# Two block programs of an image-token and attention kernel merged into one played by planned time

## The diff under test

Both parts are returned as step functions and played in one block: `play` sorts all steps of each engine by planned time (window period 403, group period 289, group start 2100) and issues them in that order. The waits that the barrier gave are written out: a group waits for the class and patch rows of its last window step, and its first use of reused memory waits for the last user. Part B's SBUF is placed from the other side (`side='right'`) over part A's, and its 8 PSUM banks are part A's by name (`BANKS`). The text rows' copy into h_tokens is four pieces at the loads (2,1), (2,2), (3,0) and (3,1). The set-up computes bias and mean products of each weight from widened vectors in one go, made on ScalarE, and the key-value weights' set-up goes ahead of the first convolution; the loads of small tables and of weights are reordered. `sum` uses strided reductions in place of additions. The diff, cut to its core:

```diff
-def order(text):
-
-    return [(name, int(k), int(lag)) for name, k, lag in (step.split('.') for step in text.split())]
-
-
-def run(engine_order, step, count):
-
-    first = min(lag for _, _, lag in engine_order)
-    final = max(lag for _, _, lag in engine_order)
-    for i in range(first, count + final):
-        for name, k, lag in engine_order:
-            if 0 <= i - lag < count:
-                step(name, i - lag, k)
+        nc.vector.tensor_tensor(self.tabs[:, 2], self.tabs[:, 2], self.rope_s[:], ALU.add).then_inc(self.S['tab_ok'], 1)
+
+
+def table(text):
+
+    return [(name, int(k), int(time)) for name, k, time in (step.split('.') for step in text.split())]
+
+
+def play(windows, window_step, groups, group_step):
+
+    turns = [(WINDOW_PERIOD * s + time, window_step, name, s, k) for s in range(STEPS) for name, k, time in windows]
+    turns += [(GROUP_START + GROUP_PERIOD * g + time, group_step, name, g, k) for g in range(GROUPS) for name, k, time in groups]
+    for _, step, name, n, k in sorted(turns, key=lambda turn: turn[0]):
+        step(name, n, k)
+
+
+def take(engine, freed, banks, semaphore, n):
+
+    seen = []
+    for bank in banks:
+        if bank in freed and freed[bank] not in seen:
+            seen.append(freed[bank])
+            engine.wait_ge(*freed[bank])
+        freed[bank] = (semaphore, n)
 
 
...
-WINDOW_PE = order("""aggT.0.2 kv.5.1 proj.0.2 xT.7.1 conv.0.0 xT.8.1 loT.0.2 conv.1.0 redT.0.1 mod.0.2 kv.6.1 q.0.1 kv.7.1
-                     xT.0.0 patT.0.2 gv.0.2 conv.2.0 kv.8.1 xT.1.0 conv.3.0 conv.4.0 conv.5.0 xT.2.0
...
+WINDOW_PE = table("""conv.0.-55 conv.1.-26 conv.2.6 xT.0.24 xT.1.41 conv.3.45 xT.2.63 conv.4.72 kv.0.90 xT.3.120 xT.4.122 conv.5.125
+                kv.1.143 kv.2.158 conv.6.172 xT.5.190 kv.3.193 conv.7.207 conv.8.225 xT.6.243 kv.4.246 kv.5.263
+                xT.7.277 kv.6.289 xT.8.324 redT.0.345 q.0.368 kv.7.395 kv.8.430 aggT.0.663 proj.0.683 loT.0.707
+                mod.0.718 patT.0.736 gv.0.738 gT.0.769 gB.0.850 ga.0.872 cl.0.910""")
+WINDOW_POOL = table("""xlo.0.-120 xlo.1.-71 xlo.2.-39 xlo.3.2 xlo.4.16 red.1.31 red.2.40 xlo.5.86 red.3.101 red.4.110 xlo.6.118
+                xlo.7.133 xlo.8.194 red.5.209 red.6.221 red.7.258 red.8.275 vw.0.551 vw.1.566 vw.2.582""")
+WINDOW_SP = table("""x.0.-398 x.1.-64 x.2.-30 rows.0.736 cls.0.970""")
+WINDOW_PERIOD = 403
...
-                    if s == 0:
-                        if k == 0:
-                            weight(w_conv_raw, 'conv_w', 'wc_in')
-                        if k == 1:
-                            weight(w_kv_raw[:], 'la_wkv', 'wl_in')
-                            sp.dma_start(cols[:], io['cols']).then_inc(S['wl_in'], 16)
-                            weight(w_q[:], 'la_wq', 'wl_in')
+                    if s == 0 and k == 0:
+                        weight(w_conv_raw, 'conv_w', 'wc_in')
+                        sp.dma_start(cols[:], io['cols']).then_inc(S['cols_in'], 16)
+                        weight(w_kv_raw[:], 'la_wkv', 'wl_in')
+                    if s == 0 and k == 2:
+                        weight(w_q[:], 'la_wq', 'wq_in')
+                        sp.dma_start(rows[:], io['rows'][0:TOKEN_ROWS].unsqueeze(0).broadcast_to([P, TOKEN_ROWS, C])
+                                     ).then_inc(S['rows_in'], 16)
                     if s == 1 and k == 0:
-                        sp.dma_start(rows[:], io['rows'][0:TOKEN_ROWS].unsqueeze(0).broadcast_to([P, TOKEN_ROWS, C])
-                                     ).then_inc(S['wg_in'], 16)
                         weight(w_gq[:], 'ga_wq', 'wg_in')
                         weight(w_gk[:], 'ga_wkv', 'wg_in', 0, C)
                         weight(w_g[:, :, 0:C], 'ga_wkv', 'wg_in', C, 2 * C)
+                    if s == 1 and k == 1:
                         weight(w_proj[:], 'la_proj_w', 'wt_in')
                         weight(w_gproj[:], 'ga_proj_w', 'wt_in')
                         weight(w_mod[:], 'mod_w', 'wt_in')
@@ -381,8 +391,9 @@
                     if s == 1 and k == 2:
                         consts.load_tables(nc, sp, io)
                         consts.load_weights(nc, sp, io)
...
-                    if s == 2 and k == 0:
-                        sp.dma_start(h_rows[:, WINDOWS + 1:, :], io['txt']).then_inc(st_txt, 16)
+                    if (s, k) in TXT_AT:
+                        b = slice(IMAGES // 4 * TXT_AT.index((s, k)), IMAGES // 4 * (TXT_AT.index((s, k)) + 1))
+                        sp.dma_start(h_rows[b, WINDOWS + 1:, :], io['txt'][b]).then_inc(st_txt, 16)
...
+        TXT_AT = [(2, 1), (2, 2), (3, 0), (3, 1)]
...
-            run(WINDOW_SP, step, STEPS)
-            for half in range(2):
-                n = len(range(half, STEPS, 2))
-                sp.wait_ge(st_rows[half], 32 * n)
-            sp.wait_ge(st_txt, 16)
-
...
+                    if s == STEPS - 1 and k == 0:
+                        pool.wait_ge(S['conv'], CELLS * STEPS)
+                        pool.wait_ge(S['kv_mm'], CELLS * STEPS)
+                        pool.wait_ge(S['stat'], CELLS * STEPS)
+                        pool.wait_ge(S['red'], (CELLS - 1) * STEPS)
+                        clear()
...
+            def widen(n):
+
+                for c in range(CC):
+                    nc.scalar.activation(beta_wide[:, n, c], consts.ones[:], ACT.Identity, scale=cols[:, 3 + n, c:c + 1])
+                    last = nc.scalar.activation(gamma_wide[:, n, c], consts.mean_row[:], ACT.Identity, scale=cols[:, n, c:c + 1])
+                last.then_inc(S['wide'], 1)
...
-            def less_mean(w, mean, signal):
-                for c in range(CC):
-                    nc.vector.tensor_tensor(w[:, c], w[:, c], mean, ALU.subtract).then_inc(S[signal], 1)
+                    nc.vector.scalar_tensor_tensor(w[:, c], w[:, c], cols[:, n, c:c + 1], mean, ALU.mult,
+                                                   ALU.subtract).then_inc(S[signal], 1)
 
...
-                    v = [kv[0:M, ring(s, j), :, C:2 * C] for j in range(PIECES)]
+                    cells = kv[0:M, ring(s, 0):ring(s, 0) + PIECES, :, C:2 * C].rearrange("p j n c -> p c (j n)")
                     dve.wait_ge(S['vw'], PIECES * s + k + 2)
-                    link(nc.vector.tensor_tensor(v[0], v[0], v[k + 1], ALU.add))
+                    if k == 0:
+                        wait(dve, S['aggT'], s)
+                        link(nc.vector.reduce_sum(agg[0:M], cells[:, :, 0:2 * LOAD_CELLS], AX_X))
+                        link(nc.vector.tensor_tensor(agg[0:M], agg[0:M], bias_kv[0:M, C:2 * C], ALU.add))
                     if k == 1:
-                        wait(dve, S['aggT'], s)
-                        link(nc.vector.tensor_tensor(agg[0:M], v[0][:, 0], bias_kv[0:M, C:2 * C], ALU.add))
-                        link(nc.vector.tensor_tensor(v[0][:, 1], v[0][:, 1], v[0][:, 2], ALU.add))
-                        nc.vector.tensor_tensor(agg[0:M], agg[0:M], v[0][:, 1], ALU.add).then_inc(S['agg'], 1)
+                        link(nc.vector.reduce_sum(agg_2[0:M], cells[:, :, 2 * LOAD_CELLS:], AX_X))
+                        nc.vector.tensor_tensor(agg[0:M], agg[0:M], agg_2[0:M], ALU.add).then_inc(S['agg'], 1)
...
+            def bias_and_mean(n, bias, mean, w):
+
+                pe_.wait_ge(S['wide'], (1, 0, 2).index(n) + 1)
+                mm(bias, chunks(beta_wide[:, n]), chunks(w))
+                mm(mean, chunks(gamma_wide[:, n]), chunks(w)).then_inc(S['b_mm'], 1)
+
+            def prepare_kv():
+                use('K0', S['b_out'], 1)
+                use('K1', S['wkv_ok'], CC)
+                pe_.wait_ge(S['wl_in'], 16)
+                bias_and_mean(1, p_kv[:, 0], p_kv[:, 1], w_kv_raw)
+
...
+GROUP_PE = table("""qk.0.-111 qk.1.-38 qkT.0.78 qk.2.92 qkT.1.151 qkT.2.231 peak.0.246 mT.0.276 scores.0.284 v.0.294 peak.1.314
+                pv.0.318 v.1.325 mT.1.339 scores.1.348 peak.2.375 oN.0.405 mT.2.409 pv.1.411 scores.2.420
+                oN.1.444 peak.3.459 oB.0.464 oB.1.492 mT.3.494 pv.2.495 scores.3.504 oN.2.514 oB.2.553
+                proj.0.556 pv.3.566 oN.3.629 yT.0.634 proj.1.646 oB.3.660 yT.1.706 proj.2.719 ffn.0.737
+                ffn.1.769 yT.2.791 ffn.2.812 twT.0.957 lora.0.973 lora.1.1175""")
...
+GROUP_PERIOD, GROUP_START = 289, 2100
...
-            return ctx.enter_context(nc.sbuf_tensor(name, shape, dt))
+            return ctx.enter_context(nc.sbuf_tensor(name, shape, dt, side='right'))
...
+        BANKS = {'A': ('V0',), 'S': ('V1', 'X0', 'X1', 'K0'), 'O': ('K1',), 'N': ('T',), 'C': ('M',)}
...
+                    s = last_step(g)
+                    for part in range(2):
+                        wait(sp, W[f'st_rows{part}'], ROWS_OUT * len(range(part, s + 1, 2)))
+                    if g == 0:
+                        sp.wait_ge(W['st_txt'], 16 * 4)
+                        sp.wait_ge(W['wg_ok'], CC)
+                        sp.wait_ge(consts.S['w_low'], 2)
...
+                    pool.wait_ge(W['patT_out'], last_step(g) + 1)
```

(85 more changed lines are left out.)

399 lines of the change are left out of this document (180 added, 219 removed).

## The program it belongs to

```python
# part A, "windows": 64 images x 9 windows x 9 cells
pe = conv_general_dilated(pixel_values, conv_w, (14, 14), 'VALID')
red = grid.mean(axis=(3, 5));  win = ...                       # window means, the 9 cells
q = _ln(red) @ la_wq;  kv = _ln(win) @ la_wkv
attn = softmax(einsum('bhnd,bhnkd->bhnk', q * scale, k_));  agg = einsum('bhnk,bhnkd->bhnd', attn, v_)
local_out = red + agg @ la_proj_w + la_proj_b
gkv = _ln(local_out) @ ga_wkv;  cls_out = cls + softmax(gq . gk) @ gv @ ga_proj_w + ga_proj_b
patch_out = local_out @ mod_w + mod_b
# part B, "groups": 64 images x 87 tokens x 256
h = concatenate([patch_out, cls_out, txt])
h = h + attention(layernorm(h))          # 16 heads of 16, q/k layernorm, rope, softmax over 87
h = h + ffn(layernorm(h))                # W_lin plus top 2 of 8 rank-4 experts
```

## Baseline

| | us |
|---|---|
| time, median of 3 runs | 846.07 (845.97 to 848.58) |
| profiled execution: its own time, its span | 839.57, 837.5 |
| TensorE matmul busy (PE) | 714.7 (85%), 9335 instructions |
| VectorE busy (DVE) | 551.5 (66%) |
| ScalarE busy (ACT) | 406.3 (49%) |
| GpSimd busy (POOL) | 426.5 (51%) |
| DMA, 53.02 MB | 24.6% of 16 engines' span on the main queue |

### One profiled run, no edit

The page is one execution under the profiler, slowest core; times in us unless marked ns, Lnnn a source line. Parts: engine busy times, 40 slices in busy tenths (PEclk is TensorE's granted clock), DMA queues, the critical chain, the costliest instruction groups (busy, mean ns, idle before and its releaser), DMA issues.

```text
span 837.5 us, 23778 instructions
## 1 busy us (share of the span) xinstructions
PE 714.7 (85%) x9335; PEld 571.8 (68%) x9335; DVE 551.5 (66%) x1225; ACT 406.3 (49%) x974; POOL 426.5 (51%) x449
## 2 busy tenths in 40 slices
PE   3978768898985526799999999999999999999984
PEld 3867656787863314678777777777787777777752
DVE  3554536687768233668778688787778878878542
ACT  2443223353431123566656566666666676566531
POOL 3544714556452066644744654755754665565311
PEclk9988889999997566999999999999999999999997
DMA  9920582141000031212122123122122222211200
GB/s 203 229 68 1 181 233 54 30 84 36 7 1 6 7 97 34 59 47 68 31 57 66 46 64 73 44 67 69 41 74 60 56 61 58 54 33 32 53 24 27
DMA packets 69476, 53.02 MB, mean 63 GB/s; under 512 B 36127, under 2 KB 68598, under 8 KB 69238
## 3 DMA queue, kind: packets, MB, share of 16 engines
q1 hardware_dynamic: 69366, 51.50, 24.6%
HBM read 33.69 MB, written 11.40 MB: 54 GB/s over the span
## 4 chain that ended last, share of the span: by engine, by line
PE 32%; DMA 11%; SPq 10%; DVE 5%; issue 3%; ACT 2%; POOL 1%; DVEq 0%; POOLq 0%; ACTq 0%
DMA out<-out_sb 9%; PE p_c L1311 7%; PE p_a L1311 7%; PE p_s L1368 3%; SPq L1066 3%; SPq L1067 3%; PE p_o L1377 3%; PE p_n L1385 2%; SPq L1056 2%; PE p_s L1352 2%; PE p_c L1422 2%; PE p_a L1335 2%; SPq L1050 2%; PE p_c L1403 1%; PE p_s L1364 1%
## 5 line engine op out<-in xcount | busy, mean ns | idle before, releaser
L1103 POOL TENSOR_TENSOR t<-t,ss_rs 116x512 f32<-116x512 f32 x48 | 51.0, 1062 | 143.8 <-ACT ss_rs L1150 143.6
L1243 DVE TENSOR_REDUCE mx<-p_s 87x16 bf16<-87x1392 f32 x64 | 102.3, 1598 | 13.2 <-PE p_s L1352 12.6
L421 POOL TENSOR_TENSOR xs_lo<-xcols,xs_hi 120x585 fp32r<-120x585 f32 (+1 forms) x45 | 63.8, 1428 | 71.8 <-ACT xs_hi L473 71.8
L1173 ACT ACTIVATE prT<-p_s 87x1392 f32<-87x1392 f32 x64 | 85.0, 1328 | 31.5 <-PE p_s L1368 31.5
L1099 POOL TENSOR_TENSOR t<-t 116x512 f32<-116x512 f32 x48 | 61.0, 1271 | 41.8 <-DVE t L1234 41.7
L1368 PE MATMUL p_s<-qr,kr 32*87 32x87 f32 x2048 | 68.8, 257 | 0.0
L1106 POOL TENSOR_TENSOR t<-t,tabs 116x512 f32<-116x512 f32 x48 | 61.1, 1274 | 1.5
L1368 PEld LDWEIGHTS p_s<-qr,kr 32*87 32x87 f32 x2048 | 60.3, 154 | 0.0
L1311 PE MATMUL p_c<-w_f,yT 128*116 128x296 f32 x192 | 56.8, 419 | 1.7 <-ACT f L1198 0.6
L1364 PE MATMUL p_s<-mxT,pick_row 32*87 32x87 bf16 x1024 | 55.7, 208 | 1.1 <-ACT mxT L1169 1.1
L1311 PE MATMUL p_c<-w_p,onT 128*116 128x256 f32 x192 | 55.1, 411 | 1.2 <-ACT yT L1192 0.9
(11 more groups left out here) (250 smaller groups left out, 1968.5 us busy)
## 6 DMA issues: line engine op xcount, KB each, us to landing
xcols<-in_x_cols SPq DMA_DIRECT2D x12, 822.7 KB, 10.5
h<-h_tokens SPq DMA_DIRECT2D x16, 348.0 KB
out<-out_sb SPq DMA_DIRECT2D x48, 116.0 KB
h_tokens<-in_txt SPq DMA_DIRECT2D x1, 4928.0 KB, 20.7
x<-in_txt_cols SPq DMA_DIRECT2D x32, 154.0 KB, 3.3
qr<-qkT SPq DMA_DIRECT2D x64, 58.0 KB, 2.0
kr<-qkT SPq DMA_DIRECT2D x64, 58.0 KB, 2.0
xcols<-in_x_cols SPq DMA_DIRECT2D x3, 759.4 KB, 6.0
```

Of the source, the lines that this page charges most:

```text
L421: nc.gpsimd.tensor_tensor(xs.lo[:, n % XS_SLOTS, :, 0:M].bitcast(F32R), raw, xs.hi[:, n % XS_SLOTS, :, 0:M], ALU.subtract).then_inc(S['xs_ ...
L1103: link(nc.gpsimd.tensor_tensor(t4, t4, ss_rs[:, b].unsqueeze(2).broadcast_to([TP, 2 * HEADS, HD]), ALU.mult))
L1173: nc.scalar.activation(prT[:, k % 2], p_s[0:SEQ, :, 0:QUADS * SEQ], ACT.Exp, scale=HD ** -0.5).then_inc(S['s_exp'], 1)
L1243: nc.vector.reduce_max(mx[:, k % 2, :, 0:QUADS], p_s[0:SEQ, :, 0:QUADS * SP].rearrange("p j (a k) -> p j a k", k=SP)[:, :, :, 0:SEQ], AX_X ...
```

## Forecast, written ahead of the run

TensorE was taken to bound the groups, with the gain where it waits, at the seam and in the set-up. The terms 30 + 8 + 14 + 10 - 5 = 57 us took 846 to 789 us, range 766 to 812.

## Timing with the edit

New time over old: 0.9343, so faster.

The changed kernel takes 791.55 us (median; 787.52 to 798.07) against 847.33 us for the kernel before on the same chip: a ratio of 0.9343, 95% interval 0.9267 to 0.9419, about 56 us less. The profiled executions are 798.07 and 839.57 us, the spans 796.4 and 837.5, so what the two traces can show is 41 us of it; executions of one kernel spread by 1 to 2% here, and the size of the gain is taken from all runs, its place from the traces.

What follows compares the result with a forecast made beforehand.

Steps and rivals of the forecast that it cites:

- The seam: Between last key-value product (256.8 us) and first q/k product (303.1): group work fills waits, about 30 of 46 us gained.
- The ramp behind the first scores: Behind 303 us, where the groups start: a fuller and faster-clocked ramp gains 8 us more.
- The set-up and the text copy: In the set-up: splitting the text copy gains 7 us, shorter weight chains another 7, together 14.
- the stall from 80 to 120 us: In the set-up: TensorE busy only 26.6 us from 80 to 120, with the DMA engines at 0.66.
- the chains of the weights: In the set-up: shorter weight chains return about half of 13 us of TensorE waits, counted as 7 us.
- the 13 us of listed waits: TensorE's set-up waits, 7.7 us for redT and 5.3 us for cls_n; each of two remedies returns about half.
- Tighter window steps: In the window steps: tighter steps give about 10 us.
- head-of-line waits of the shared order: In the queues: new waits from one shared order of both stages take back 5 us.
- The steady groups: Between 450 and 800 us: TensorE busy 339 of 350 us, groups of about 30 us can give almost nothing.
- The strongest way to the other side: In every group, a step planned ahead of work it depends on: 4.5 us more each, 72 over 16, about 861 us.

Runs made afterwards that it cites:

- a third run: Changed kernel with the store of a step's patch rows planned at 777 in place of 736, behind the image loads: 775.17 us, ratio 0.9207.

## Looking back

### Why the prediction came true in the total, and which of its terms did not

The forecast was 789 us, with 766 to 812 as the range, and the measured time 791.55 (787.52 to 798.07). The main cause of the measured gain of 56 us has two parts, the set-up with its loads and the overlap of group work with the last windows, and the planned order takes back some of it. With all group work put behind the window work, and with the old order of the window steps, the merged kernel took 804.9 us, 0.9554 of the kernel before: **set-up and loads give 38 us** (the reductions and the dropped barrier are in it). With the planned window order in place of the old one it took 822.5 us, ratio 0.9734: **the planned order costs 15 to 18 us**. With the groups let in between the windows it is the changed kernel, 791.6 us, ratio 0.9343: **the overlap gives 31 to 33 us**. By the ratios 38 - 15 + 33 = 56. The first of these is uncertain by about 6 us, the other two by about 10 (estimates from the intervals of the ratios); the traced spans have 30, -15 and 26.

*The seam, forecast at 30 us of overlap.* Right in reason and size: with the groups put behind the windows the kernel took 31 to 33 us more. In the traces the distance from the last key-value product to the first scores falls from 70.6 to 40.4 us. The reason to count no more than 30 of the 46 us, that the first group is a serial chain and the windows give things up late, fits the traces, but one thing that holds the seam was not named: GpSimd clears four tiles, 7.2 us, in the middle of the last window step. Doing it twice put the first scores 6.9 us and the median time 8.2 us later, so what is added there lies in the path at full length; what leaving it out would give was not tried. The Trainium skill, page "TensorE: Matmul & The Clock Gate", section "Architectural detail: the array is 16× 32×32, not 1× 128×128", says that GpSimd works strictly first in, first out in each of its cores' queues. The trace agrees: the second and third value product could have followed the first, which started at 252.6 us, but they started at 261.2, when the clears had ended. Behind them came the scaling of a group tile (264.1 us) on GpSimd and, on VectorE, a sum that had waited 9.0 us for them and then a rotation that TensorE's transposes needed; TensorE waited 14.1 us, until 268.8.

*The ramp behind the first scores, forecast at 8 us.* It did not come. From the first scores to the end of the span the kernel before needs 510.2 us and the changed one 515.2. The low-clock stretch of the kernel before, 280 to 330 us, lies almost whole ahead of its first scores at 327.3 us, so its gain is within the 30 us just given: the term counted the same gap twice. The 5 us are no loss that the runs establish: with the store of patch rows moved that distance is 506.6 us, with the text copy in one piece 511.4, and 505.8 to 510.9 in three variants of the kernel before.

*The set-up and the text copy, forecast at 7 + 7 us.* This is the term that was most off: 38 us where 14 were forecast. The waits named were real. (The dropped barrier alone shows no part in the 38: with the groups behind and the old order, the way from the last key-value product to the first scores was 77.1 us, against 70.6 with the barrier.) One row of the trace was not read: the queue that issues all DMAs waited 48.8 us, until 90.5 us, for a tile that GpSimd zeroes late, and every image load of the third step and the text copy stood behind it. The changed kernel zeroes that tile at 2.2 us, and its queue waits for it no more. Zeroing it early, and nothing else, made the kernel before about 8 us faster (5 to 11) and its third step 45.0 us in place of 58.0. The forecast put the stall from 80 to 120 us down to the long copy. Splitting the copy alone does give 8.8 us in the kernel before, but in the changed kernel it gives nothing (792.4 us with the copy in one piece, the third step 55.0 us against 55.1): the one piece goes out there at 46.8 us, and the next image loads only at 86.3. Both remedies act on the same wait: ScalarE's 10.2 us for image loads, until 117.3 us in the kernel before, is gone with either. The other term, the chains of the weights, was mis-sized too: moving only the class token's set-up by one or two cells removed 7.9 us of TensorE's waits, made the second step 9.8 us shorter and the kernel about 5 us faster (2 to 8). The forecast took about half of the 13 us of listed waits for each of its two terms, which is their full sum once and no more, and the clock comes on top of them: behind the wait of 5.3 us for cls_n five matmuls took 1.42 us that had taken 0.83 ahead of it, and the granted clock was 0.50 from 60.2 to 64.0 us, the lower of the two levels, 1.2 GHz, after TensorE had been idle. The Trainium skill says on the same page ("What's actually happening") that the throttled state is the default and activity releases it; the trace agrees, with 0.50 from 260 to 280 us, where TensorE was busy 8.3 of 20 us. The second and third step, 51.3 and 58.0 us, became 34.3 and 47.6 with the new set-up and the old order. How the rest of the 38 us splits between the joined weight products, the earlier weight loads and the reductions was not tried; 5.1 us of the lead are there at the end of the first step.

*Tighter window steps, forecast at +10 us, and head-of-line waits of the shared order (work held up behind a waiting instruction of its queue), at -5.* Wrong in sign: without the groups the planned window order costs 15 to 18 us against the old one. By the traces it does so in steps 2, 3 and 4 (4.2, 7.2 and 2.9 us); in step 3 TensorE waits 4.6 us for w_raw ahead of a class product. A second part is in the queue that issues loads. The store of a step's patch rows is planned at 736 (in the units of the order's lists), the image loads of the step after next at 742 and 776, so in one queue these loads wait for the end of the window chain, and in step 5, once the groups are let in, a group's row load stands ahead of them as well: they went out at 186.7 us, the first landed 13.5 us later, and TensorE waited 7.7 us. With the store planned at 777 the kernel took 775.2 us, 12 to 16 us less. Steps 3 and 4 fell from 55.1 and 44.9 to 53.7 and 39.5 us, which is part of the cost of the order, as they were as long without the groups; step 5 fell from 48.3 to 38.9, and it had been long only with the groups let in (39.5 without them). The rest of the order's cost was not isolated. The forecast named head-of-line waits, but priced them at 5 us and put none of them in the queue that issues loads.

*The steady groups, forecast unchanged.* Right: 338.8 busy of 350 us against 339.2. The strongest way to the other side, 4.5 us more in every group, did not happen.

So the total came true by luck, as errors cancelled: the seam with its ramp was forecast at 38 and gave 31 to 33, the set-up with the text copy at 14 and gave 38, the order at +5 and gave -15 to -18.

### What to carry to other kernels

When two stages are merged, measure the overlap, the order and the set-up as separate runs: here each was worth 15 to 38 us, and one had the other sign. Read the waits of the DMA-issuing queue before any other row of a slow start; a small transfer that waits for a late fill, or a store that waits for the end of a chain, holds every load behind it, and its price appears many microseconds later on other engines. Fills of reused memory at a seam are worth moving to an engine that is idle there, or behind the work that others wait for; the runs show what such fills cost, and moving them was not tried.

### What the runs showed of the hardware

An image load of 759 KB landed in 6.8 us with no group load ahead of it, and in 13.5 us with one of 348 KB issued 0.4 us earlier; both times the second image load followed at once. In a third run, with the same loads 0.3 us behind the group load but 20 us earlier in the kernel, they landed in 12.0 and 12.6 us. At the speed of the first, 348 KB would add about 3 us (an estimate) where 6.7 were added, so more than the bytes is at work; what it is was not isolated. Behind a wait of 5.3 us of TensorE in a dense stretch, five matmuls took 1.42 us that had taken 0.83, at a granted clock of 0.50 in place of 1.00. GpSimd took 2.43 us to fill a tile of 128 x 2800 floats, and four fills of 7.2 us together, done a second time, moved the first scores by 6.9 us.
